# Two heads in the array's row halves, one wait per ring bank, and the diagonal mask moved to VectorE

### What does this kernel compute?

```python
def attn(x, W_exp, b_exp, W_comp, b_comp):          # x is the normed input
    q, k, v = split(x @ W_exp + b_exp)              # 16 heads, hd = 16
    scores = einsum('bhqd,bhkd->bhqk', q, k) * rsqrt(16.)
    scores = where(key <= query, scores, -1e10)
    return (softmax(scores) @ v) @ W_comp + b_comp
def ffn(x, w_gate, w_up, w_down):                   # x is the normed input
    g, u = x @ (w_gate / 127).T, x @ (w_up / 127).T
    return (silu(g) * u) @ (w_down / 127).T
x = x + attn(layernorm(x), ...)
x = x + ffn(layernorm(x), ...)
```

### What does the change do?

Query and key now lie in one tile, `qk`, whose partitions 0 to 63 belong to the even and 64 to 127 to the odd head of a pair. Each half has 48 rows of products and two rows for the maximum (ones on the key side). A score matmul contracts 48 or 50 rows of one half, with neither zeros nor the other head's rows. Ring events come in groups of two, one head from each half, each into a bank of its own with a wait of its own. On the diagonal the small blocks of 128 and 256 keys, which filled a bank with four or two heads and got their mask from an extra matmul (identity times mask), now hold at most two heads per bank and are masked by VectorE, block by block, in the instruction that takes the maximum. The order on TensorE becomes: scores of both pairs, the first ring group, the value matmuls, the other ring groups. The loads of a chunk become twelve of 64 KB in place of six of 64 KB and three of 128 KB; the fills of the query rows with zeros go, and the whole key side is filled with ones before it is loaded.

```diff
-PAIR = 2 * HD
-ROWS = 3 * PAIR
+HALF = P // 2
+ROWS = 3 * HD
 ROWSM = ROWS + 2
+TERMS = ((0, 0), (0, 1), (1, 0))
...
-        self.q = sbuf(nc, ctx, f"q_sb{b}", [P, UH, S], F32R)
-        self.k = sbuf(nc, ctx, f"k_sb{b}", [P, PAIRS, S], F32R)
+        self.qk = sbuf(nc, ctx, f"qk_sb{b}", [P, 2, PAIRS, S], F32R)
...
+    def q(self, h, rows, toks):
+        at = HALF * (h % 2)
+        return self.qk[at:at + rows, 0, h // 2, toks]
+
+    def k(self, h, rows, toks):
+        at = HALF * (h % 2)
+        return self.qk[at:at + rows, 1, h // 2, toks]
...
+        for r, term in enumerate(TERMS):
+            for x, part in enumerate(term):
+                rows = qk_scratch[part, bass.ds(x * D + g * (UH * HD), UH * HD), toks].rearrange(
+                    "(pair e r) t -> e r pair t", e=2, r=HD)
+                for e in range(2):
+                    row = HALF * e + HD * r
+                    sp.dma_start(self.qk[row:row + HD, x, :, here].bitcast(F32), rows[e]).then_inc(self.loaded[c], 16)
...
-            pool.memset(ops[1].q[0:ROWS].bitcast(F32), 0.0).then_inc(q_zero, 1)
-            pool.wait_ge(q_zero, 1)
-            pool.memset(ops[1].k[ROWS:ROWSM].bitcast(F32), 1.0).then_inc(k_ones, 1)
+            pool.memset(ops[1].qk[:, 1].bitcast(F32), 1.0).then_inc(k_ones, 1)
...
 def maxima_events():
...
-            events += [("scores", c, t, (h,), x) for h in range(UH) for x in range(c)]
-
-            n = {0: UH, 1: 2 if c else 1}.get(t, 1)
-            events += [("scores", c, t, tuple(range(h, h + n)), c) for h in range(0, UH, n)]
-        at = [len(events) * i // (CT * (c + 1)) for i in range(CT * (c + 1) + 1)]
-        steps += [events[lo:hi] for lo, hi in zip(at, at[1:])]
+            groups += [[("scores", c, t, (h + e,), x) for e in range(2)] for x in range(c) for h in range(0, UH, 2)]
+            if c and t < 2:
+                groups.append([("scores", c, t, (e, e + 2), c) for e in range(2)])
+            else:
+                groups += [[("scores", c, t, (h + e,), c) for e in range(2)] for h in range(0, UH, 2)]
+        at = [len(groups) * i // (CT * (c + 1)) for i in range(CT * (c + 1) + 1)]
+        steps += [groups[lo:hi] for lo, hi in zip(at, at[1:])]
...
-                masked = kind == "scores" and event[4] == c and len(event[3]) == 1
+                masked = kind == "scores" and event[4] == c
...
-                    if masked:
-                        dve.tensor_tensor_reduce(unread[:, k % RING, 0:n], bank[:, 0:n], consts.mask[:, CH - n:CH], 1.0, NEG,
-                                                 ALU.add, ALU.max, part_max[:, c % 2, heads[0], t, x:x + 1]
-                                                 ).then_inc(ring_free, 1)
-                    else:
-                        dve.tensor_reduce(part_max[:, c % 2, heads[0]:heads[-1] + 1, t, x],
-                                          bank[:, 0:len(heads) * n].rearrange("p (h q) -> p h q", q=n), AX.X, ALU.max
-                                          ).then_inc(ring_free, 1)
+                    for e, h in enumerate(heads):
+                        here, to = slice(e * n, (e + 1) * n), part_max[:, c % 2, h, t, x:x + 1]
+                        if masked:
+                            read = dve.tensor_tensor_reduce(unread[:, k % RING, here], bank[:, here], consts.mask[:, CH - n:CH],
+                                                            1.0, NEG, ALU.add, ALU.max, to)
+                        else:
+                            read = dve.tensor_reduce(to, bank[:, here], AX.X, ALU.max)
+                    read.then_inc(ring_free, 1)
...
-                        mm = pe.matmul(bank[:, e * n:(e + 1) * n], q[0:ROWS, h, q_at:q_at + P],
-                                       keys[0:ROWS, h // 2, x * CH:x * CH + n], start=(e == 0), stop=True,
+                        mm = pe.matmul(bank[:, e * n:(e + 1) * n], ops[b].q(h, ROWS, slice(q_at, q_at + P)),
+                                       ops[b].k(h, ROWS, slice(x * CH, x * CH + n)), start=(e == 0), stop=True,
                                        skip_group_check=True)
-                    if x == c and len(heads) > 1:
-                        last_keys = bank[:, 0:len(heads) * n].rearrange("p (h k) -> p h k", k=n)[:, :, n - P:n]
-                        mm = pe.matmul(last_keys, consts.ident_r[:], consts.mask_r[:, None, :].to_broadcast([P, len(heads), P]),
-                                       start=False, stop=True, skip_group_check=True)
...
-                    mm = pe.matmul(score_ps[pair][:, e, lo:CH], ops[b].k[0:ROWSM, pair, jj * P:(jj + 1) * P],
-                                   ops[b].q[0:ROWSM, 2 * pair + e, c * CH + lo:(c + 1) * CH], start=True, stop=True)
+                    mm = pe.matmul(score_ps[pair][:, e, lo:CH], ops[b].k(2 * pair + e, ROWSM, slice(jj * P, (jj + 1) * P)),
+                                   ops[b].q(2 * pair + e, ROWSM, slice(c * CH + lo, (c + 1) * CH)), start=True, stop=True)
...
                     scores(s, b, c, jj, 0)
+                    scores(s, b, c, jj, 1)
                     fills(now[0:1])
-                    scores(s, b, c, jj, 1)
-                    fills(now[1:3])
                     if len(pending) > LAG:
                         weigh(*pending.pop(0))
-                    fills(now[3:])
+                    fills(now[1:])
```

More of the change, by code:

```diff
@@ L60 @@
 LEAD = 22
-QK_LOADS, V_LOADS = 9 * 16, 16
+QK_LOADS, V_LOADS = 12 * 16, 16
 PRING = 8
 RING = 3
+SLOTS = 2
 NEG = -1.0e30
@@ L96, in __init__, with max_rows @@
         self.v_loaded = [ctx.enter_context(nc.semaphore(f"v_loaded{b}_{c}")) for c in range(QC)]
+    def q(self, h, rows, toks):
[4 more added lines that the diff above has]
+        return self.qk[at:at + rows, 1, h // 2, toks]
+    def max_rows(self, h, toks):
+        at = HALF * (h % 2) + ROWS
+        return self.qk[at:at + 2, 0, h // 2, toks]
     def load(self, sp, qk_scratch, v_scratch, g, c):
@@ L139, in project @@
         xT_lo = sbuf(nc, ctx, "xT_lo", [P, 2, KD, CH], F32R)
-        qk_now = [unit1.q[:, 2 * b:2 * b + 2, :].rearrange("p x (m t) -> p x m t", m=QKT) for b in range(2)]
+        qk_now = [unit1.qk[:, b].rearrange("p x (m t) -> p x m t", m=QKT) for b in range(2)]
         qk_hi, qk_lo = [[qk_now[b][:, part] for b in range(2)] for part in range(2)]
@@ L155, in project @@
         v_full, v_done = sem("v_full"), sem("v_done")
-        mask_zero, mask_made, rounded = sem("mask_zero"), sem("mask_made"), sem("rounded")
-        q_zero, k_ones, v_zero, v_ones = sem("q_zero0"), sem("k_ones0"), sem("v_zero0"), sem("v_ones0")
+        mask_zero, mask_made = sem("mask_zero"), sem("mask_made")
+        k_ones, v_zero, v_ones = sem("k_ones0"), sem("v_zero0"), sem("v_ones0")
         block = ctx.enter_context(nc.Block())
@@ L197, in _ @@
                 sp.wait_ge(v_stored[b], QC // 2 * 16 + FREE)
-            sp.wait_ge(q_zero, UH)
             sp.wait_ge(k_ones, 1)
@@ L226, in _ @@
             pool.wait_ge(mask_made, 1)
[L228 to L231, removed]
+            inverse_deviation(0)
+            pool.memset(unit0.qk[:, 1].bitcast(F32), 1.0).then_inc(k_ones, 1)
+            inverse_deviation(1)
+            pool.memset(unit0.v[:], 0.0).then_inc(v_zero, 1)
             inverse_deviation(2)
[L233 to L237, removed]
             pool.wait_ge(v_zero, 1)
@@ L310, in _ @@
             norm(1)
-            dve.tensor_copy(consts.ident_r[:], consts.ident[:]).then_inc(rounded, 1)
-            dve.wait_ge(mask_made, 1)
-            dve.tensor_copy(consts.mask_r[:], consts.mask[:, CH - P:CH]).then_inc(rounded, 1)
             with dve.Fori(0, NCH // 2 - 1) as i:
@@ L369, in maxima_events @@
     for c in range(QC):
-        events = []
+        groups = []
         for t in range(CT):
-            events += [("scores", c, t, (h,), x) for h in range(UH) for x in range(c)]
-            n = {0: UH, 1: 2 if c else 1}.get(t, 1)
-            events += [("scores", c, t, tuple(range(h, h + n)), c) for h in range(0, UH, n)]
-        at = [len(events) * i // (CT * (c + 1)) for i in range(CT * (c + 1) + 1)]
-        steps += [events[lo:hi] for lo, hi in zip(at, at[1:])]
+            groups += [[("scores", c, t, (h + e,), x) for e in range(2)] for x in range(c) for h in range(0, UH, 2)]
[5 more added lines that the diff above has]
+        steps += [groups[lo:hi] for lo, hi in zip(at, at[1:])]
     return steps
@@ L388, in ring_events @@
         u, a = divmod(i + LEAD, JU)
-        now = [] if last and u else [(u, e) for e in maxima[a]]
+        now = [] if last and u else [[(u, e) for e in group] for group in maxima[a]]
         for c in range(QC):
@@ L392, in ring_events @@
             if a == end % JU and not (last and u - end // JU > 0):
-                now.append((u - end // JU, ("max_rows", c)))
+                now.append([(u - end // JU, ("max_rows", c))])
             if i == start and not (first and c == 0):
-                now.append((0 if c else -1, ("ctx_rows", (c - 1) % QC)))
```

(50 more changed lines are left out.)

### What did one profiled run look like?

One profiled execution on the slowest core, in us unless ns is written; L12 is line 12 of the kernel. 1 busy time (PEld: TensorE's weight loads), 2 busy tenths in 40 slices (PEclk: granted clock), 3 DMA queues, 4 the chain that ended last, 5 costly groups with the idle time before them and its releaser, 6 DMA issues. The chain is left out here.

```text
span 1343.1 us, 24119 instructions
## 1 busy us (share of the span) xinstructions
PE 1266.8 (94%) x7352; PEld 805.0 (60%) x7352; DVE 981.9 (73%) x2036; ACT 694.3 (52%) x882; POOL 189.6 (14%) x327
## 2 busy tenths in 40 slices
PE   3996899999999999999999999999999969999998
PEld 2884555555555555555555555555554358888887
DVE  6875988788888877888887788888784045665553
ACT  2331456656656664665665566566657723333332
POOL 4101430010010001001000100100110021211100
PEclk9996899999999997999999799999999979999999
DMA  2799133024005103300410320040000121111100
GB/s 74 284 304 281 17 60 60 6 52 72 6 9 91 32 2 61 65 6 15 93 22 3 64 61 6 21 94 16 2 9 6 42 72 47 47 47 47 47 16 32
DMA packets 134254, 76.90 MB, mean 57 GB/s; under 512 B 89600, under 2 KB 113152, under 8 KB 134144
## 3 DMA queue, kind: packets, MB, share of 16 engines
q1 hardware_dynamic: 134144, 75.53, 22.1%
HBM read 45.62 MB, written 29.36 MB: 56 GB/s over the span
## 5 line engine op out<-in xcount | busy, mean ns | idle before, releaser
L610 ACT ACTIVATE probs<-score_ps 128x1024 f32<-128x1024 f32 (+3 forms) x640 | 543.2, 894 | 344.6 <-PE score_ps L718 343.0
L640 DVE TENSOR_REDUCE part_max<-ring 128x1 f32<-128x512 f32 (+2 forms) x848 | 550.0, 686 | 102.6 <-PE ring L696 63.6
L696 PE MATMUL ring<-k_sb,q_sb 96*128 96x512 f32 (+3 forms) x1280 | 444.2, 401 | 18.8 <-PEq L123 11.9
L718 PE MATMUL score_ps<-q_sb,k_sb 98*128 98x512 f32 (+3 forms) x1280 | 380.9, 381 | 5.8 <-issue 5.5
L696 PEld LDWEIGHTS ring<-k_sb,q_sb 96*128 96x128 f32 x1280 | 240.5, 195 | 186.7 <-DVE part_max L640 99.3
L738 PE MATMUL out_ps<-probs,v_sb 128*32 128x512 f32 (+3 forms) x2560 | 302.6, 546 | 1.1 <-POOL probs L569 1.1
L718 PEld LDWEIGHTS score_ps<-q_sb,k_sb 98*128 98x128 f32 x1280 | 227.9, 193 | 120.3 <-ACT probs L610 67.5
L569 POOL TENSOR_SCALAR_AFFINE_SELECT probs<-probs 128x256 f32<-128x256 f32 x256 | 103.4, 408 | 793.5 <-ACT probs L610 790.7
L636 DVE CUSTOM_DVE_ANT_0 unread<-ring,mask 128x384 bf16<-128x384 f32 (+2 forms) x288 | 164.2, 599 | 44.0 <-PE ring L696 40.7
L738 PEld LDWEIGHTS out_ps<-probs,v_sb 128*32 128x32 f32 x2560 | 50.8, 108 | 104.0 <-issue 72.6
L959 ACT ACTIVATE silu<-g_ps 128x512 f32<-128x512 f32 x48 | 28.6, 596 | 114.0 <-PE u_ps L1094 114.0
(11 more groups left out here) (105 smaller groups left out, 1212.0 us busy)
## 6 DMA issues: line engine op xcount, KB each, us to landing
qk_scratch<-q_sb SPq DMA_DIRECT2D x32, 512.0 KB, 5.2
q_sb<-qk_scratch SPq DMA_DIRECT2D x192, 64.0 KB, 2.7
k_sb<-qk_scratch SPq DMA_DIRECT2D x96, 128.0 KB, 2.9
xt<-in_L_attn_x SPq DMA_DIRECT2D x8, 512.0 KB, 3.7
v_scratch<-v_sb SPq DMA_DIRECT2D x8, 512.0 KB, 5.9
v_sb<-v_scratch SPq DMA_DIRECT2D x32, 128.0 KB, 3.4
ctx_scratch<-ctx_out SPq DMA_DIRECT2D x32, 128.0 KB, 2.0
ctx_now<-ctx_scratch SPq DMA_DIRECT2D x8, 512.0 KB, 3.9
```

Of the source, the lines that this page charges most:

```text
L610: act.activation(probs[:, n % PRING, :, lo:CH], score_ps[pair][:, :, lo:CH], ACT.Exp, scale=SCALE).then_inc(probs_done, 1)
L640: dve.tensor_reduce(part_max[:, c % 2, heads[0]:heads[-1] + 1, t, x], bank[:, 0:len(heads) * n].rearrange("p (h q) -> p h q", q=n), AX.X, ...
L696: mm = pe.matmul(bank[:, e * n:(e + 1) * n], q[0:ROWS, h, q_at:q_at + P], keys[0:ROWS, h // 2, x * CH:x * CH + n], start=(e == 0), stop=Tr ...
L718: mm = pe.matmul(score_ps[pair][:, e, lo:CH], ops[b].k[0:ROWSM, pair, jj * P:(jj + 1) * P], ops[b].q[0:ROWSM, 2 * pair + e, c * CH + lo:(c ...
```

### How long did it take before?

| | |
|---|---|
| time, median of 3 runs | 1346.44 us (1343.94 to 1346.92) |
| span of the profiled execution | 1343.1 us |
| TensorE matmul busy | 1266.8 us (94%) |
| TensorE weight loads busy | 805.0 us (60%) |
| VectorE busy | 981.9 us (73%) |
| ScalarE busy | 694.3 us (52%) |
| GpSimd busy | 189.6 us (14%) |
| mean granted TensorE clock | 0.97 |

### Faster or slower?

Run time went down by 4.8%.

The kernel takes 1280.05 us (1274.83 to 1287.85 over four runs) against 1346.11 us before (1343.94 to 1346.92, now four runs): a ratio of 0.9516, 95% interval 0.9475 to 0.9557. The profiled execution is the quickest of the four, 1274.83 us, with a span of 1273.1 us against 1343.1, 70.0 us less.

A forecast was written before the change was run, and what follows sets the result against it. TensorE was taken to bound the kernel, then VectorE: 700 us of work plus about 15 gives 715, at 93% busy 770 instead of 854, 84 us saved. Forecast 1260 us, 8 in 10 between 1222 and 1312.

The forecast's parts named there:

- TensorE set the pace before: Attention stage before the change: TensorE bounds the kernel, 2.83 us per full-size step, busy 257.13 of 260 us.
- Two heads run side by side in the row halves: Score and ring matmuls: eight slots become four, so TensorE needs 1.9 to 2.3 us per step instead of 2.83.
- The forecast's 0.23 to 0.33 us for a pair: Score and ring matmuls: estimated time of each of four slots per step, the more for the weight load ahead.
- VectorE is the next limit, busy 93% of the time: Attention stage after the change: VectorE becomes the limit, floor 715 us, at 93% busy 770 us.
- The added maxima, some 15 us of VectorE's time: Diagonal blocks: grouped maxima become four masked ones each, up to 0.8 us per chunk, about 15 us over 32 chunks.
- The stage shortened by 84 us, from 854 to 770: Attention stage, about 170 to 1024 us: VectorE's 715 us at 93% busy gives 770 us, 84 us saved.
- The strongest way to the other side: Attention stage: halves do not overlap, TensorE keeps 2.83 us, scores wait for exponentials, maxima added: 1360 us; slower had 0.09.

### Why was the prediction right in direction and 20 us too fast?

**TensorE set the pace before: right.** The forecast read it from a step in which TensorE's matmuls follow each other without a gap. In a unit of 40 steps at the full clock TensorE was busy 112.62 of 112.83 us, and with a quarter of VectorE's work taken away the kernel before took 1349.11 us, no less than its 1346.

**Two heads run side by side in the row halves: right, and this is the main cause of the gain.** With the 96- and 98-row layout put back, its loads and fills with it, and everything else of the change kept, the kernel took 1340.61 us, so 60 of the 66 us go with the row halves. The mechanism is in the trace: where nothing waits, four score matmuls of 512 columns take 0.47 us to the next matmul, and 0.93 us in the kernel with the full rows. Where only two heads of one half stood ready, their rows last 0.73 us, against 0.50 for two from both halves. The forecast's 0.23 to 0.33 us for a pair covers the 0.24 of the scores and just misses the 0.34 of a ring pair behind the value matmuls; a single ring matmul took as long in that place before (708.47 to 708.81 us). The Trainium skill, "TensorE: Matmul & The Clock Gate", section "Part 3: Packing small matmuls — row/col tiling", has matmuls in different row groups of the array run concurrently. This case's trace agrees for two halves, with the figures above.

**VectorE is the next limit, busy 93% of the time: only in part.** In a unit at the full clock it is busy 92.81 of 102.76 us, 90%, and TensorE's ring weight loads waited 302 us for it, in part under its own matmuls. But when 768 maximum instructions read half of their columns, VectorE's work in a unit fell by 23 us and the unit by 6.7 us, to 96.10. VectorE was then at 72%, ScalarE at 72%, and TensorE's matmul rows still covered 93.41 us. What holds the 96 us was not taken apart further. Even there the ring's weight loads stood 31.4 us behind VectorE's maxima (38.4 in the changed kernel's unit), so a less busy VectorE does not make the waits for a bank go away. And the stretch from the last ring matmul to the last copy, without any maxima, still took 44.3 us (47.2 before). So waits between scores, exponentials and values in TensorE's program order are a likely part of the rest, which is argued here and not shown. By the Trainium skill, "TensorEngine Tiling (Array Packing)", section "PSUM Bottleneck", tiling speeds up TensorE but not the emptying of PSUM, which may then become the bottleneck. The trace agrees in kind, with VectorE's share going from 84% to 90% of a unit. That it is not the whole limit here is shown by the run with half of the columns.

**The added maxima, some 15 us of VectorE's time: not found.** There are 1280 maximum instructions in place of 1136, but from the first exponential to the last ring matmul VectorE was busy 692.7 us in place of 707.8. In a unit at the full clock it was 92.81 in place of 94.61 us, and 94.73 with the full rows put back and the new maxima kept, so the maxima themselves add 0.1 us a unit. Durations do not add up here, because instructions that stand directly behind each other overlap: the 768 plain ones last 684 ns each and occupy 484.4 us, 631 ns each. Before, at the same length, they occupied 650 ns each:

```profile
L640 DVE TENSOR_REDUCE part_max<-ring 128x1 f32<-128x512 f32 x768 | 498.9, 685 | 65.3 <-PE ring L696 63.6
```

**The stage shortened by 84 us, from 854 to 770: 75.5 measured, and in part by luck.** This is the sum's main term: VectorE's 715 us of work at a busy share of 93%. From the first exponential to the last ring matmul the stage took 781.0 us after 856.5. Two misses met in it: the work was 692.7 us, less than forecast, and the share 89%, also less. With the real work and the forecast's share the sum would have said 745 us, 36 too few. From there to the last copy 2.9 us more were saved, at which the forecast put nothing, 78.4 in all.

**What the forecast left out: TensorE's clock.** It took every matmul at the full clock. After the change the granted clock stood at one half (1.2 GHz) from 101.3 us, 3.7 us after the last projection matmul ended, to 193.5 us; before, from 106.3 to 130.2 and from 143.8 to 150.6 us. With the full rows put back and the rest of the change kept it was from 107.2 to 131.1 us and 10.2 us more, so the longer half clock came with the row halves. The opening of the attention stage, in which the first maxima are found, took 60.57 us at 0.50 where it had taken 51.05 at 0.78, and it began 3.8 us earlier, so the first exponential came 5.7 us later. The part behind the attention lost 2.7 us. So the span fell by 78.4 - 5.7 - 2.7 = 70.0 us. The other three runs had clocks of 0.940, 0.931 and 0.925 and took 1275.76, 1284.33 and 1287.85 us: each hundredth of clock is worth some 7 us, and the median lies 5 us above the profiled run. Of the 20 us by which the forecast was too fast, 8 are the attention (86 forecast in all, 78.4 found from the first exponential to the last copy), 8 the opening and the part behind, and 4 the other runs, which had less clock than the profiled one.

**The strongest way to the other side** (the halves do not overlap, 1360 us) did not come: the four score matmuls halved their time. Kernels with the row halves did come out slower when neighbours stood in one half, 1318 us with the heads of a score tile so ordered and 1339 with the ring's (1346 with its longest runs). At or near the full clock a unit took 105.2 and 105.3 us in them, against 102.8. Over eight units that is some 20 us, an estimate, of the 38 and 59 us that they lost to the changed kernel; the rest goes with something that the forecast did not name, the half clock.

### What carries over to other kernels?

Where TensorE sets the pace and a contraction needs at most half of the rows, put two of them into the row halves: here it halved what a pair of score matmuls costs, for little more than another layout of the operands. Do not expect the saving in full: read what TensorE waits for next, here among others VectorE's freeing of one bank after another, and test it by taking work from that engine, since here an engine busy 90% of the time was not yet the whole limit. Compare kernels of this kind in stretches at the same granted clock, and forecast the clock too: the kernels with half-row matmuls here spent more of their time at half of it than those with full rows.

### What was not expected of the hardware?

The order of the heads hardly mattered to the overlap: in the order 0, 2, 1, 3, two of one half and then two of the other, four score matmuls passed in 0.46 us, as in the order 0, 1, 2, 3 (0.47 us), and in 0.67 us in both where full-height value matmuls followed. It mattered where only the two of one half were ready: 0.73 us, against 0.50 for two from both halves.

The granted clock went with the order of half-row matmuls. With ring neighbours of one half the mean was 0.90 in the profiled run (0.872 to 0.907 over ten) and one unit took 132.73 us at 0.72 where the same work takes 105.26 at 1.00; with score tiles of one half it was 0.91 (0.910 and 0.919 in two runs); with alternating halves 0.94 (0.925 to 0.943 over four); with 96 and 98 rows 0.97. In the seventh unit TensorE's matmul rows cover 97% of the time with ring neighbours of one half, 96% with score tiles of one half, 96% with alternating halves and all of it with the full rows. So among the half-row kernels the busy share does not tell which will lose more of its clock. Why it stays down longer in some was not found.
